# A mixture-of-experts layer: 14 full and 7 half blocks of one expert each in place of 21 masked segments

### What does this kernel compute?

```python
probs = jax.nn.softmax(h_flat @ router_w, axis=-1)
gates, idx = jax.lax.top_k(probs, TOPK)
gates = gates / gates.sum(-1, keepdims=True)
combine = jnp.zeros((N, E)).at[jnp.arange(N)[:, None], idx].add(gates)
hid = jax.nn.relu(jnp.einsum('nd,edf->nef', h_flat, exp_w1) + exp_b1)
eout = jnp.einsum('nef,efd->ned', hid, exp_w2) + exp_b2
y = jnp.einsum('ned,ne->nd', eout, combine)
x = x + y.reshape(x.shape)
...
out = jnp.stack([x0 * ct + x1 * st, -x0 * st + x1 * ct, x2 * cp + x3 * sp, -x2 * sp + x3 * cp], axis=-1)
```

### What was edited?

Each expert's rows get blocks of their own. An expert's rows beyond its whole blocks of 128 go to one more full block or to one or two half blocks of 64, by the size of the rest, so that 14 full and 7 half blocks always suffice; unfilled rows are gathered as token 0 and scattered to rows that nobody reads. Two halves share a unit: columns 0 to 63 use one expert's weights, 64 to 127 another's. A unit of halves computes layer 2 with the weights as the stationary operand, so its result is transposed and is turned back by TensorE. Addresses of blocks are fixed, masks and registers fall away, and a finished block is rotated straight from PSUM. The arithmetic that finds the blocks, and TensorE's sums for the places, now stand ahead of the dense unit that was first. There are 18 gathers and scatters in place of 14, and 21 loads of weights as before.

```diff
@@ -29,13 +29,20 @@
 
 
 
+
+
+
+
 NTS = NT - 1
 PAIRS = TOPK * NTS
-NB = TOPK * NTS
-SEG = NB + E - 1
-SEGP = 24
+FULL = TOPK * NTS
+HALVES = E - 1
+PAIRED = (HALVES + 1) // 2
+NB = FULL + PAIRED
+FETCH = FULL + HALVES
+HP = P // 2
 HEAD = 4
-UNITS = SEG + E
+UNITS = NB + E
 FACTORS = 6
 WBUF = 8
 B1_AT = FF + C * D
...
         ps_place = bank[3][:, 64:64 + NTS * E]
...
+        y_rows = nc.dram_tensor("y_rows", [TOPK * N + NB * P, D], F32, kind="Internal").ap()
...
@@ -272,19 +286,39 @@
                             out_tok[:, first:last, :].rearrange("p j d -> p (j d)")).then_inc(out_done, 16)
 
         def expert_of(u):
-            return u if u < HEAD else u - SEG
+            return u if u < HEAD else u - NB
 
         def is_dense(u):
-            return u < HEAD or u >= HEAD + SEG
-
-        def weights(u):
-            return dw[expert_of(u)] if is_dense(u) else w[(u - HEAD) % WBUF]
+            return u < HEAD or u >= HEAD + NB
+
+        def is_paired(u):
+            return HEAD + FULL <= u < HEAD + NB
+
+        def fetches(u):
+
+            if is_dense(u):
+                return []
+            if not is_paired(u):
+                return [u - HEAD]
+            first = FULL + 2 * (u - HEAD - FULL)
+            return [i for i in (first, first + 1) if i < FETCH]
+
+        def parts(u):
+
+            if is_dense(u):
+                return [(dw[expert_of(u)], 0, P)]
+            if not is_paired(u):
+                return [(w[(u - HEAD) % WBUF], 0, P)]
+            return [(w[i % WBUF], n * HP, (n + 1) * HP) for n, i in enumerate(fetches(u))]
+
+        def rows_of(b):
+            return HP if b == NB - 1 and HALVES % 2 else P
 
         def wait_weights(engine, u):
             if is_dense(u):
                 engine.wait_ge(dw_in[expert_of(u)], 16)
-            else:
-                engine.wait_ge(w_in[(u - HEAD) % WBUF], 16 * ((u - HEAD) // WBUF + 1))
+            for i in fetches(u):
+                engine.wait_ge(w_in[i % WBUF], 16 * (i // WBUF + 1))
 
         block = ctx.enter_context(nc.Block())
 
...
             nc.gpsimd.tensor_tensor(gate_parts[:, :, :, 1], gates[:, :, 1:], gate_parts[:, :, :, 0], ALU.subtract).then_inc(parts_done, 1)
 
             def gather(b):
+                n = rows_of(b)
                 nc.gpsimd.indirect_dma_start(
-                    out=xg[:, b, :], out_offset=None, in_=h_rows[:, :],
-                    in_offset=bass.IndirectOffsetOnAxis(ap=token_at[:, b:b + 1], axis=0)).then_inc(xg_in[b], 16)
+                    out=xg[0:n, b, :], out_offset=None, in_=h_rows[:, :],
+                    in_offset=bass.IndirectOffsetOnAxis(ap=token_at[0:n, b:b + 1], axis=0)).then_inc(xg_in[b], 16)
 
             def scatter(b):
-                pool.wait_ge(y_turned, b + 1)
+                n = rows_of(b)
+                pool.wait_ge(y_read, HEAD + b + 1)
                 if b == 0:
                     pool.wait_ge(pair_done, 1)
                 nc.gpsimd.indirect_dma_start(
-                    out=y_rows[:, :], out_offset=bass.IndirectOffsetOnAxis(ap=pair_at[:, b:b + 1], axis=0),
-                    in_=y_rot[:, b, :], in_offset=None).then_inc(y_out, 16)
+                    out=y_rows[:, :], out_offset=bass.IndirectOffsetOnAxis(ap=pair_at[0:n, b:b + 1], axis=0),
+                    in_=y_rot[0:n, b, :], in_offset=None).then_inc(y_out, 16)
 
             pool.wait_ge(h_out, 16 * B)
...
                         act.wait_ge(l2_done, u - 2)
-                nc.scalar.activation(chunk(hid[u % 3], c), chunk(ps_hid[u % 3], c), ACT.Relu,
-                                     bias=weights(u)[:, B1_AT + c:B1_AT + c + 1]).then_inc(relu_done, 1)
+                for weights, lo, hi in parts(u):
+                    ins = nc.scalar.activation(hid[u % 3][:, c * P + lo:c * P + hi], ps_hid[u % 3][:, c * P + lo:c * P + hi], ACT.Relu,
+                                               bias=weights[:, B1_AT + c:B1_AT + c + 1])
+                ins.then_inc(relu_done, 1)
 
...
             with nc.allow_low_precision("counts up to 14 are exact in fp16"):
-                step = mark(nc.vector.tensor_reduce(pick_sum[:], picked[:, :, 1:].rearrange("p k t e -> p e k t"), AXIS.XY, ALU.add))
+                nc.vector.tensor_reduce(pick_sum[:], picked[:, :, 1:].rearrange("p k t e -> p e k t"), AXIS.XY, ALU.add).then_inc(picks_summed, 1)
             dve.wait_ge(gap_sum_done, 1)
             nc.vector.reciprocal(gates[:, 0, :], gap_sum[:]).then_inc(gate_done, 1)
-            marked(step)
-            with nc.allow_low_precision("counts up to 16 are exact in fp16"):
-                nc.vector.tensor_tensor_scan(bound_part[:, 1:E + 1], pick_sum[:], pick_sum[:], 0.0, ALU.add, ALU.bypass).then_inc(bounds_done, 1)
-
+
+
+
+            dve.wait_ge(pe_counts, 1)
+            link(nc.vector.tensor_scalar(whole_key[:], ps_counts, FLOOR, ROUND, ALU.subtract, ALU.add))
+            nc.vector.scalar_tensor_tensor(minus_rest[:], whole_key[:], ROUND, ps_counts, ALU.subtract, ALU.subtract).then_inc(counts_read, 1)
+            dve.wait_ge(counts_read, 1)
+            larger_step = mark(nc.vector.tensor_tensor(larger[:], minus_rest[:].unsqueeze(1).to_broadcast([P, E, E]),
+                                                       minus_rest[:].unsqueeze(2).to_broadcast([P, E, E]), ALU.is_lt))
+            second_step = mark(nc.vector.tensor_scalar(second_half[:], minus_rest[:], -(HP + 0.5) / P, None, ALU.is_lt))
+            mark(nc.vector.tensor_reduce(minus_k[:], minus_rest[:], AXIS.X, ALU.add))
+            marked(larger_step)
+            rank_step = mark(nc.vector.tensor_reduce(rank[:], larger[:], AXIS.X, ALU.add))
+            marked(second_step)
+            halves_step = mark(nc.vector.scalar_tensor_tensor(rest_halves[:], minus_rest[:], -0.5 / P, second_half[:], ALU.is_lt, ALU.add))
+            marked(rank_step)
+            link(nc.vector.tensor_scalar(rest_full[:], rank[:], minus_k[:, 0:1], -0.5, ALU.add, ALU.is_lt))
+            full_step = mark(nc.vector.scalar_tensor_tensor(n_full[:], whole_key[:], ROUND, rest_full[:], ALU.subtract, ALU.add))
+            marked(halves_step)
+            half_step = mark(nc.vector.scalar_tensor_tensor(n_half[:], rest_full[:], 0.5, rest_halves[:], ALU.is_lt, ALU.mult))
+            marked(full_step)
+            full_step = mark(nc.vector.tensor_tensor_scan(end_full[:], n_full[:], n_full[:], 0.0, ALU.add, ALU.bypass))
+            marked(half_step)
+            half_step = mark(nc.vector.tensor_tensor_scan(end_half[:], n_half[:], n_half[:], 2.0 * FULL, ALU.add, ALU.bypass))
+
+            def by_tile(a):
+                return a.unsqueeze(1).to_broadcast([P, NTS, E])
+
+            place = ps_place.rearrange("p (t e) -> p t e", t=NTS)
             dve.wait_ge(pe_place, 1)
-            link(nc.vector.tensor_tensor(placed[:], picked[:, :, 1:], ps_place.rearrange("p (t e) -> p t e", t=NTS).unsqueeze(1).to_broadcast([P, TOPK, NTS, E]),
-                                         ALU.mult))
+            over_step = mark(nc.vector.tensor_tensor(over[:], place, by_tile(n_full[:]), ALU.is_ge))
+            marked(full_step)
+            full_step = mark(nc.vector.tensor_tensor(start_full[:], end_full[:], n_full[:], ALU.subtract))
+            marked(half_step)
+            half_step = mark(nc.vector.tensor_tensor(start_half[:], end_half[:], n_half[:], ALU.subtract))
+            marked(full_step)
+            nc.vector.tensor_tensor(full_at[:], place, by_tile(start_full[:]), ALU.add).then_inc(place_read, 1)
+            marked(half_step)
+            link(nc.vector.scalar_tensor_tensor(to_half[:], start_half[:], 0.5, end_full[:], ALU.mult, ALU.subtract))
+            marked(over_step)
+            link(nc.vector.tensor_tensor(moved[:], over[:], by_tile(to_half[:]), ALU.mult))
+            dve.wait_ge(place_read, 1)
+            link(nc.vector.tensor_tensor(place_at[:], full_at[:], moved[:], ALU.add))
+            link(nc.vector.tensor_tensor(placed[:], picked[:, :, 1:], place_at[:].unsqueeze(1).to_broadcast([P, TOPK, NTS, E]), ALU.mult))
             link(nc.vector.tensor_reduce(slot[:], placed[:].rearrange("p k t e -> p (k t) e"), AXIS.X, ALU.add))
             dve.wait_ge(tab_in, 16)
...
 
-            nc.vector.tensor_copy(bounds[:], ps_bounds).then_inc(bounds_read, 1)
-            dve.wait_ge(bounds_read, 1)
-            link(nc.vector.tensor_scalar(first_key[:], bounds[:, 0:E], FLOOR, ROUND, ALU.subtract, ALU.add))
-            link(nc.vector.scalar_tensor_tensor(inside[:], first_key[:], ROUND, bounds[:, 0:E], ALU.subtract, ALU.is_lt))
-            step = mark(nc.vector.tensor_tensor_scan(inside_sum[:], inside[:], inside[:], 0.0, ALU.add, ALU.bypass))
+            for lo, hi, ends in ((0, FULL, end_full), (FULL, FETCH, end_half)):
+                step = mark(nc.vector.tensor_tensor(past[:, lo:hi], tab[0:1, BLOCK_NO + lo:BLOCK_NO + hi].unsqueeze(2).to_broadcast([1, hi - lo, E - 1]),
```

(209 more changed lines are left out.)

46 lines of the change are left out of this document (16 added, 30 removed).

### What did one profiled run look like?

One profiled execution on the slowest core, in us unless ns is written; L12 is line 12 of the kernel. 1 busy time (PEld: TensorE's weight loads), 2 busy tenths in 40 slices (PEclk: granted clock), 3 DMA queues, 4 the chain that ended last, 5 costly groups with the idle time before them and its releaser, 6 DMA issues.

```text
span 89.4 us, 2216 instructions
## 1 busy us (share of the span) xinstructions
PE 75.7 (85%) x606; PEld 68.6 (77%) x606; DVE 57.0 (64%) x254; ACT 41.0 (46%) x141; POOL 41.0 (46%) x81
## 2 busy tenths in 40 slices
PE   4966994999996949999999997999999999998000
PEld 1325841999995929999999996999999999997000
DVE  0389298865996365173656779575677667767591
ACT  0524544025685005761665554567756775671000
POOL 7317677740047787777400004444664466440330
PEclk9999999858999999999999999999999999999965
DMA  0947999998507889999998988879981100112934
GB/s 13 301 87 250 318 365 343 246 408 341 190 6 252 265 270 285 338 388 408 406 381 287 311 287 296 283 230 278 302 261 70 59 33 29 37 59 28 356 124 138
DMA packets 8939, 20.85 MB, mean 233 GB/s; under 512 B 1440, under 2 KB 4576, under 8 KB 8928
## 3 DMA queue, kind: packets, MB, share of 16 engines
q1 hardware_dynamic: 6640, 17.79, 59.1%
q0 software_dynamic: 896, 1.84, 5.6%
q10 hardware_dynamic: 1392, 1.09, 4.3%
HBM read 18.75 MB, written 1.97 MB: 232 GB/s over the span
## 4 chain that ended last, share of the span: by engine, by line
PE 59%; DMA 20%; DVE 9%; issue 3%; ACT 3%; POOL 1%; SPq 1%; ACTq 0%; DVEq 0%
PE bank L933 27%; PE bank L941 23%; DMA xg<-h_rows,token_at 5%; DMA x_tok<-in_x 5%; DMA y_tok<-y_rows 4%; DMA h_rows<-h_tok 4%; DMA y_rows<-y_rot,pair_at 3%; PE bank L887 2%; PE bank L880 2%; PE bank L907 2%; DVE out_tok L851 2%; PE bank L874 1%; DVE out_tok L850 1%; DVE feat_part L576 1%; POOL xg L398 1%
## 5 line engine op out<-in xcount | busy, mean ns | idle before, releaser
L478 ACT ACTIVATE hid<-bank,w 128x128 f32<-128x128 f32 x84 | 23.8, 369 | 21.1 <-PE bank L933 21.1
L406 POOL DMA_INDIRECT y_rows<-y_rot,pair_at x14 | 13.6, 971 | 22.6 <-DVE y_rot L763 22.6
L933 PE MATMUL bank<-xt,w 128*128 x168 | 22.4, 277 | 1.5 <-DVE xt L743 1.5
L941 PE MATMUL bank<-w,hid 128*128 128x128 f32 x168 | 22.2, 275 | 0.0
L933 PEld LDWEIGHTS bank<-xt,w 128*128 128x128 f32 x168 | 20.3, 192 | 2.0 <-issue 1.9
L941 PEld LDWEIGHTS bank<-w,hid 128*128 128x128 f32 x168 | 20.4, 192 | 0.0
L398 POOL DMA_INDIRECT xg<-h_rows,token_at x14 | 13.7, 977 | 9.5 <-DMA h_rows<-h_tok 5.5
L797 DVE SCALAR_TENSOR_TENSOR y_all<-bank,mine,y_all 128x128 f32 x21 | 7.4, 350 | 11.2 <-PE bank L941 11.0
L478 ACT ACTIVATE hid<-bank,dw 128x128 f32<-128x128 f32 x32 | 8.9, 378 | 3.7 <-PE bank L933 3.7
L933 PE MATMUL bank<-scaled,dw 128*128 128x128 f32 x64 | 9.3, 295 | 0.0
L941 PE MATMUL bank<-dw,hid 128*128 128x128 f32 x64 | 8.3, 278 | 0.5 <-DVE dense L777 0.5
(11 more groups left out here) (161 smaller groups left out, 83.4 us busy)
## 6 DMA issues: line engine op xcount, KB each, us to landing
w<-in_experts SPq DMA_DIRECT2D x21, 514.0 KB, 4.7
dw<-in_experts SPq DMA_DIRECT2D x8, 514.0 KB, 8.4
x_tok<-in_x SPq DMA_DIRECT2D x2, 256.0 KB, 3.6
y_tok<-y_rows SPq DMA_DIRECT2D x2, 256.0 KB, 3.6
half_c<-in_halves SPq DMA_DIRECT2D x1, 448.0 KB, 9.0
b2r<-in_b_rows SPq DMA_DIRECT2D x1, 256.0 KB, 9.4
h_rows<-h_tok SPq DMA_DIRECT2D x2, 128.0 KB, 2.1
h_rows<-h_tok ACTq DMA_DIRECT2D x2, 128.0 KB, 3.0
```

The lines of the kernel that those rows point to most:

```text
L406: nc.gpsimd.indirect_dma_start(out=y_rows[:, :], out_offset=bass.IndirectOffsetOnAxis(ap=pair_at[:, b:b + 1], axis=0), in_=y_rot[:, b, :], ...
L478: nc.scalar.activation(chunk(hid[u % 3], c), chunk(ps_hid[u % 3], c), ACT.Relu, bias=weights(u)[:, B1_AT + c:B1_AT + c + 1]).then_inc(relu ...
L933: ins = nc.tensor.matmul(chunk(ps_hid[u % 3], c), chunk(weights(u), c), moving, start=True, stop=True)
L941: ins = nc.tensor.matmul(ps_y[u % 2], chunk(hid[u % 3], c), weights(u)[:, FF + c * D:FF + (c + 1) * D], start=c == 0, stop=c == C - 1)
```

### How long did it take before?

| what | us |
|---|---|
| median of 3 runs | 92.59 (90.8 to 93.76) |
| profiled execution, time | 91.3 |
| profiled execution, span | 89.4 |
| TensorE (PE) busy | 75.7 (85%) |
| weight loads (PEld) busy | 68.6 (77%) |
| VectorE (DVE) busy | 57.0 (64%) |
| ScalarE (ACT) busy | 41.0 (46%) |
| GpSimd (POOL) busy | 41.0 (46%) |

### What was expected?

TensorE time was taken to bound the 21 segments, with the token gather deciding their start. Terms +0.9, +0.3, +0.5, +0.5 and -0.6 add 1.6 to 92.59, about 94.2 us; range 89.5 to 96.5.

### Faster or slower?

New time over old: 1.0245, so slower.

The change makes the kernel slower: 94.48 us (median of 20 runs) against 93.3 us (20 runs of the kernel before, timed again beside it). Executions come in an undisturbed and a slower state, and every ratio here compares undisturbed runs alone: the change stands at 1.0245 of the kernel before (95% interval 1.018 to 1.031), some 2.3 us more, while its profiled execution, 99.85 us, is its longest and a slow one, with a lower TensorE clock than most, so that its length as a whole isn't compared.

The account below looks back on a forecast made before the run.

Parts of the forecast that it names:

- the halves save no TensorE time: In the sparse segments: stationary load sets the pace, so seven halves keep 112 instructions and about 12.5 us, saving nothing.
- The strongest other side: Halves on TensorE: 64 columns run in half the time, 6.2 us go, ending near 88 us; faster by over 2%: 0.25.
- Eight transposes: TensorE in the sparse stretch: four gathered blocks and four transposes back are added, 8 at 0.11 us, +0.9 us.
- The later tail: Kernel's end: last scatter waits for one more dense layer 1, 0.9 us; shorter VectorE work returns part, +0.5 us.
- The front: Before the segments: gather at 26.6 instead of 25.81 us, TensorE's register read of 0.64 us goes; net +0.3 us.
- A second fall of the clock in front: Ahead of the segments: TensorE idles longer while VectorE works and may fall to its lower clock again, +0.5 us.
- VectorE's stalls that vanish: VectorE stalls in the kernel before would vanish with the change, -0.6 us.

### Why was the prediction right?

**The main cause of the outcome: the halves save no TensorE time, and what was added for them stands uncovered.** The prediction held that loading the 128x128 stationary weights, not streaming the columns, sets the pace, so that the 112 instructions of seven halves take the 12.5 us of seven full segments. Measured: the seven halves took 12.55 us, the seven segments 12.50. With 16 columns instead of 64, sixteen instructions took 1.70 us against 1.73 at the same full clock. With one set of weights for both halves, so the same columns and half the loads, eight instructions took 0.84 to 0.89 us in place of sixteen, and the kernel 90.63 us, 0.9911 of the kernel before, where the change has 1.0245. So nothing pays for the work that the change adds, and it ends some 2.3 us behind (94.48 us against 93.3 by the medians). It is shown that the columns don't set the pace; that it is the load, and not some other fixed price of an instruction, is likely but no run separates the two. The Trainium skill, page "TensorE: Matmul & The Clock Gate", section "LDWEIGHTS (loading the stationary operand)", prices a load by its columns and not by its rows; worked out from its formula, 128 columns take 107 ns, an estimate. The trace agrees at that width, with 1.70 us / 16 = 0.106; no run here isolates a narrower load.

**The strongest other side, 88 us if 64 columns ran in half the time, fell with it.** Even then 6.2 us would hardly have come back in full: where half the loads were left out, TensorE stood 1.5 us waiting for weights from HBM.

**Eight transposes (four gathered blocks more, four results turned back), +0.9:** as sized; the chain has them at 0.11 to 0.20 us each.

**The later tail, one dense layer 1 more ahead of the last scatter, +0.5:** right. From the last sparse layer 2 to the end the change takes 13.0 us, the kernel before 12.4. With the halves' layer 2 not turned it took 12.0.

**The front, where VectorE finds the blocks ahead of the gather, net +0.3:** about right in size, by luck in its pieces. In the profiled execution the tile with the pairs' places stood at 23.00 us (23.0 forecast) and the token numbers at 26.32 (26.4), but there the router ran at the lower clock, 1.5 us longer than before. In three traces with the same front and a faster router (1.92 us for its 16 products) the places stood at 21.8 to 22.2 us and the token numbers at 25.3 to 25.8. GpSimd then needed 0.82 us to its first gather, where it had needed 0.28 us behind the store of the normalised features, and the gather began at 26.3 to 26.8 us, at 25.81 before. In the two of these whose weights come in the change's order the first sparse layer 1 started at 33.2 us, at 33.13 before; counted from the normalised features, which came 0.3 and 0.6 us earlier there, it is 0.4 and 0.7 us later. With the block arithmetic left out altogether the kernel took 93.71 us, within the interval of the change, because TensorE's dense layers then hold up the sums for the token numbers. So the front is a small part of the loss.

**A second fall of the clock in front, +0.5:** it came in two traces of kernels with the change's front and cost almost nothing. There TensorE ran the three dense layers 1 behind the router at 0.50 of full speed, 5.3 us long, and the token numbers waited only 0.2 us for it. In the profiled execution the clock was at 0.50 from the router's first product at 14.7 us to 20.0 us and full from 25.4 to 34.3 us. It fell later, behind a stop of 2.09 us at the fourth sparse layer 1, which the prediction did not have. Stops of 0.8 and 1.0 us at that place stand in two more traces of kernels built from the change, two others have 0.1 and 0.2, and with the first weights fetched earlier the stop moved to the gathered rows and the kernel took 97.16 us.

**VectorE's stalls that vanish, -0.6:** this step failed. The kernel before lost one stop of 0.5 us to VectorE, at 54.5 us, and the layer behind it was 0.25 us longer. From its chain:

```profile
54.60 0.29 DVE xt L743
...
55.02 1.15 PE bank L933 x8
```

In the change layers 1 of six blocks are lengthened instead, in the stretch in which VectorE also rotates x. From the chain that ended last, and from the timeline the weight load that opens one of these layers:

```profile
51.82 1.14 PE bank L971 x8
...
53.96 0.96 PE bank L971 x8
...
55.92 1.15 PE bank L971 x8
```

```profile
60.02 0.97 PEld L971 LDWEIGHTS bank<-xt,w 128*128 128x128 f32 x8 [0.18 <-DVE xt L808]
```

Eight instructions take 0.95 to 1.15 us there instead of 0.89, and the load waited 0.18 us for VectorE's copy of the transposed block. Six blocks in a row lose 0.06 or 0.25 us each, by turns, 1.0 us in all; for the three longer ones the profile names VectorE. The same six are lengthened in the other traces of kernels with the change's order. So the term came out at about +0.2 in place of -0.6.

So the forecast of 94.2 us (measured 94.48) was right in its main mechanism, and its closeness is luck: the stalls returned nothing, the clock's price in front hardly came, the stop for the first weights was not foreseen, and the forecast started from 92.59 us for the kernel before, which was timed again at 93.3. The rise forecast was 1.6 us; measured are some 2.3 by the ratio and 1.2 by the two medians. How this loss divides between transposes (0.9), tail (0.6), VectorE's delays and the stop for the first weights is read from traces; no run separated the shares.

### What carries over to other kernels?

Before you halve a product's columns, ask whether the load of its stationary operand is the longer side: the narrowest product in the trace tells its price (16 router products with 8 columns took 2.04 us at a clock of 0.90, or 0.115 us each at full clock, where segments with 128 columns take 0.112). Splitting work by weights pays only if loads fall too, and the work that the split needs (turning back, blocks, addresses) is paid in any case. And look at the next supply behind the one you relieve; here it was the weights from HBM.

### What did the runs show of the hardware that was not expected?

- TensorE's clock fell while the engine was never idle in the records. Behind two layers of 16 instructions with 16 moving columns each, and full layers between them, it went from 1.00 to 0.50, the lower of its two levels (1.2 of 2.4 GHz). It had 0.50 over a stretch of 19.80 us in which the engine was busy throughout, and 16 instructions took 3.2 us. With 64 columns the halves had 1.00. The same page of the Trainium skill, section "What's actually happening", says that the clock follows how busy the array was lately; the busy time in the profile's rows does not show what it follows.
- Two halves whose stationary operands have 64 columns, with results in different rows, took 1.51 us for 16 instructions of 128 moving columns, where 16 with 128 stationary and 64 moving columns took 1.73. But one such half alone took 1.02 us for 8 where it had taken 0.84, and the first weight load of the layer behind started 0.17 us late each time, so that almost nothing was gained.
- GpSimd's first gather followed 0.82 us after VectorE's token numbers in five traces, and 0.28 us after the h store in that of before.
